# Graph-attention kernel with residual norms: vector work moved between head units, and the tail shared with GpSimd

**Profile.** The page is one execution under the profiler, slowest core; times in us unless marked ns, Lnnn a source line. Parts: engine busy times, 40 slices in busy tenths (PEclk is TensorE's granted clock), DMA queues, the critical chain, the costliest instruction groups (busy, mean ns, idle before and its releaser), DMA issues.

```text
span 241.2 us, 8076 instructions; the slowest of 8 cores (235.8 to 241.2 us)
## 1 busy us (share of the span) xinstructions
PE 190.7 (79%) x3602; PEld 179.8 (75%) x3602; DVE 190.1 (79%) x402; ACT 186.1 (77%) x176; POOL 140.4 (58%) x110
## 2 busy tenths in 40 slices
PE   8999899759949892999699799899996969860000
PEld 8697666649949892999699799899996969850000
DVE  1123846999989999999999999969819966999970
ACT  2489986999999999936999199999999993005620
POOL 1030009899999999899999999507103920755000
PEclk9966868875886888688688888888898899997555
DMA  5999999920567589964800200000000000000432
GB/s 131 266 133 66 72 88 86 145 54 3 37 54 56 39 173 114 96 55 106 226 22 3 90 3 5 3 3 5 3 3 3 4 3 5 3 3 1 153 126 82
DMA packets 7961, 15.20 MB, mean 63 GB/s; under 512 B 624, under 2 KB 5488, under 8 KB 7920
## 3 DMA queue, kind: packets, MB, share of 16 engines
q0 software_dynamic: 1152, 4.19, 23.6%
q1 hardware_dynamic: 6624, 10.16, 17.3%
q10 hardware_dynamic: 144, 0.26, 0.3%
HBM read 25.04 MB, written 2.16 MB: 113 GB/s over the span
## 4 chain that ended last, share of the span: by engine, by line
DVE 41%; ACT 26%; PE 21%; issue 6%; POOL 3%; ACTq 0%; DVEq 0%; POOLq 0%
ACT Us L405 26%; DVE Lm L628 7%; PE acc L492 6%; DVE seen L634 5%; DVE Gm L627 4%; PE acc L473 3%; PE acc L548 3%; PE acc L457 3%; DVE st L696 2%; PE acc L481 2%; DVE st L682 2%; DVE hx L664 2%; PE acc L556 2%; DVE acc L651 2%; DVE acc L661 2%
## 5 line engine op out<-in xcount | busy, mean ns | idle before, releaser
L405 ACT ACTIVATE Us<-sB,dpos 128x1024 fp8e4<-128x1024 f32 x128 | 167.9, 1443 | 13.5 <-DVE Lm L628 10.7
L559 PE MATMUL acc<-Xh,Lm 128*128 128x65 f16 x768 | 112.6, 204 | 0.0
L561 PE MATMUL acc<-Xh,Lm 128*128 128x65 f16 x768 | 112.2, 203 | 0.0
L548 PE MATMUL acc<-Xh,Gm 128*128 128x130 f16 x512 | 76.2, 247 | 15.0 <-issue 9.7
L561 PEld LDWEIGHTS acc<-Xh,Lm 128*128 128x128 fp8e4 x768 | 80.9, 105 | 0.0
L559 PEld LDWEIGHTS acc<-Xh,Lm 128*128 128x128 fp8e4 x768 | 79.7, 104 | 0.0
L551 PE MATMUL acc<-Xh,Gm 128*128 128x65 f16 x512 | 70.9, 199 | 6.6 <-DVE Lm L628 6.6
L553 PE MATMUL acc<-Xh,Gm 128*128 128x65 f16 x512 | 70.8, 200 | 0.0
L548 PEld LDWEIGHTS acc<-Xh,Gm 128*128 128x128 fp8e4 x512 | 56.4, 111 | 15.9 <-issue 14.1
L551 PEld LDWEIGHTS acc<-Xh,Gm 128*128 128x128 fp8e4 x512 | 52.0, 102 | 7.3 <-DVE Lm L628 7.2
L627 DVE TENSOR_TENSOR Gm<-Us,Mt 128x2048 uint32<-128x2048 uint32 (+1 forms) x18 | 41.3, 2295 | 14.1 <-ACT Us L405 14.0
(11 more groups left out here) (117 smaller groups left out, 230.7 us busy)
## 6 DMA issues: line engine op xcount, KB each, us to landing
Mt<-adj_cols POOLq DMA_DIRECT2D x8, 512.0 KB, 15.3
sB<-score_rows SPq DMA_DIRECT2D x6, 512.0 KB, 9.4
xT<-x_cols SPq DMA_DIRECT2D x4, 512.0 KB, 8.9
xT<-x SPq DMA_DIRECT2D x2, 1024.0 KB, 10.2
out<-xT SPq DMA_DIRECT2D x1, 1024.0 KB, 5.0
out<-xT SPq DMA_DIRECT2D x1, 512.0 KB, 4.0
out<-xT SPq DMA_DIRECT2D x2, 256.0 KB, 2.4
wc<-w_cols ACTq DMA_DIRECT2D x1, 256.0 KB, 3.8
```

Source lines behind the costliest of these rows:

```text
L405: last = nc.scalar.activation(Us[:, q, :, c], sB[:, n % SCORE_ROWS, :], ACT.Relu, bias=dpos[:, h, 4 * q + c:4 * q + c + 1], scale=BIG, sat ...
L548: nc.tensor.matmul(acc[:, bank, g:g + PAIR], upper, v[:, 0:PAIR], start=first, stop=False, skip_group_check=True)
L559: nc.tensor.matmul(acc[:, bank, l:l + E1], lower, v[:, PAIR:PAIR + E1], start=False, stop=False, skip_group_check=True)
L561: last = nc.tensor.matmul(acc[:, bank, l:l + E1], lower, v[:, PAIR + E1:2 * PAIR], start=False, stop=final, skip_group_check=True)
```

**Timings so far.**

- median of 3 runs: 241.98 us (241.52 to 242.78)
- the profiled execution's own time: 242.96 us
- its span on the slowest core (core 7): 241.2 us (cores: 235.8 to 241.2)
- busy on core 7: TensorE, VectorE, ScalarE, GpSimd: 190.7, 190.1, 186.1, 140.4 us
- granted clock, cores 0 to 5 / 6 and 7: 0.874 to 0.889 / 0.783 and 0.788
- chain that ended last, by engine: VectorE 41%, ScalarE 26%, TensorE 21%, issue 6%, GpSimd 3%
- ScalarE comparisons (L405): 128 of 1443 ns
- issue to landing of a store of 1024 / 512 / 256 KB: 5.0 / 4.0 / 2.4 us

**Computes.**

```python
# x (8, 2048, 256) f32, adj (8, 2048, 2048) in {0, 1}, H = 4 heads of HO = 64, T = 5 edge types
h = einsum('bnd,hde->bhne', x, W)
e_src = einsum('bhne,hte->bhtn', h, a_src)
e_dst = einsum('bhne,hte->bhtn', h, a_dst)
weight = sum over t of (adj == t + 1) * (e_src[t][:, None] + e_dst[t][None, :])
weight = leaky_relu(weight, 0.01)
weight = where(adj == 0, -1e9, weight)
attention = softmax(weight, axis=-1)
out = relu(attention @ h + bias) + h
out = layernorm(out, eps=1e-6) * gamma + beta        # over the 64 columns of a head
y = layernorm(x + concat_heads(out), eps=1e-5)       # over all 256 columns
```

**Change tried.** Five things are changed together. (1) In units 1 to 3, VectorE ran seven passes over the adjacency words (`look`), the largest-value reduction of the second half and the two guards; they now run spread over units 2 to 7, between the two calls of `masks`. (2) The statistics of the first half's output rows run inside unit 7 instead of after it. (3) Units 0 to 3 ("wide") used products of 130 columns for the upper mask and for the lower mask on even tiles; now the lower mask's products are all two of 65 columns, and VectorE's two operations that added the spare part are gone. (4) In the tail, GpSimd applies the last head's norm to four of the eight tiles (four operations of 128x256), and VectorE to the other four; the output statistics of the second half are taken in one pass of 256 columns instead of passes of 192 and 64. (5) ScalarE's order in the tail and the split of the last tiles change: VectorE normalises three of the last four tiles instead of two, and the last two stores hold three tiles and one instead of two and two.

```diff
@@ -119,7 +119,6 @@
         xT = sb("xT", [P, Q, KB, 512])
         xr = xT[:].rearrange("p q k i -> p (q k i)").rearrange("p (t d) -> p t d", d=D)
         low = sb("low", [P, HT, E1])
-        spares = sb("spares", [P, HT // 2, E1])
         Tt = sb("Tt", [P, TILES // 2, E1])
         We = sb("We", [P, KB, WE])
         wc = sb("wc", [P, H // 2, D])
@@ -147,7 +146,7 @@
         st = sb("st", [P, HT, 6])
         mv1 = sb("mv1", [P, UNITS, HT, 2])
         rs1 = sb("rs1", [P, UNITS, HT])
-        st2 = sb("st2", [P, HT, 12])
+        st2 = sb("st2", [P, HT, 6])
         mv = sb("mv", [P, HT, 2])
         mvt = sb("mvt", [P, HT, 2])
         mvh = sb("mvh", [P, HT, 2])
@@ -224,6 +223,7 @@
         nm_done = sem("nm_done")
         y_done = sem("y_done")
         y_last = sem("y_last")
+        lnt = sem("lnt")
         v_step = sem("v_step")
         p_step = sem("p_step")
         flag_in = sem("flag_in")
@@ -305,8 +305,8 @@
 
             store(y_done, 1, 0, HT)
             store(y_done, 2, HT, 4)
-            store(y_last, 1, HT + 4, 2)
-            store(y_done, 3, HT + 6, 2)
+            store(y_last, 1, HT + 4, 3)
+            store(y_done, 3, HT + 7, 1)
 
         @block.gpsimd
         def _(pool):
@@ -376,6 +376,13 @@
             pool.wait_ge(const_in, 16 * 3)
             for n in range(UNITS - 1):
                 head_apply(n)
+            shape = [P, 4, HO]
+            pool.wait_ge(lnt, 1)
+            v, y = hx[:, HT:HT + 4, H - 1, 0:HO], xr[:, HT:HT + 4, (H - 1) * HO:H * HO]
+            chain(G.tensor_tensor(v, v, mvh[:, 0:4, 0:1].to_broadcast(shape), ALU.subtract))
+            chain(G.tensor_tensor(v, v, rsh[:, 0:4].unsqueeze(2).to_broadcast(shape), ALU.mult))
+            chain(G.tensor_tensor(v, v, gammaB[:, (H - 1) * HO:H * HO].unsqueeze(1).to_broadcast(shape), ALU.mult))
+            G.tensor_tensor(y, y, v, ALU.add).then_inc(res, 1)
 
         @block.scalar
         def _(act):
@@ -439,16 +446,17 @@
                     if 2 <= n < 7 and q == 3:
                         head_deviation(n - 2)
             head_deviation(5)
+            deviation(mv[:, :, 1], rs2[:], var2, std2, 1, epsO)
             head_deviation(6)
-            deviation(mv[:, :, 1], rs2[:], var2, std2, 1, epsO)
+            normalise(0, 0, 6, rs2, 1)
             deviation(mvh[:, 0:4, 1], rsh[:, 0:4], varh, stdh, 1, epsH)
-            normalise(0, 0, 6, rs2, 1)
+            normalise(0, 6, 2, rs2, 1).then_inc(y_done, 1)
+            deviation(mvh[:, 4:8, 1], rsh[:, 4:8], varh, stdh, 2, epsH)
             deviation(mvt[:, 0:4, 1], rst[:, 0:4], vart, stdt, 1, epsO)
-            normalise(0, 6, 2, rs2, 1).then_inc(y_done, 1)
-            normalise(1, 0, 4, rst, 2).then_inc(y_done, 1)
-            deviation(mvh[:, 4:8, 1], rsh[:, 4:8], varh, stdh, 2, epsH)
+            normalise(1, 0, 3, rst, 2)
             deviation(mvt[:, 4:8, 1], rst[:, 4:8], vart, stdt, 2, epsO)
-            normalise(1, 6, 2, rst, 3).then_inc(y_done, 1)
+            normalise(1, 3, 1, rst, 2).then_inc(y_done, 1)
+            normalise(1, 7, 1, rst, 3).then_inc(y_done, 1)
 
         @block.tensor
         def _(pe):
@@ -552,14 +560,10 @@
                                              skip_group_check=True)
                             nc.tensor.matmul(acc[:, bank, g:g + E1], upper, v[:, E1:PAIR], start=False, stop=False,
                                              skip_group_check=True)
-                        if wide(n) and t % 2 == 0:
-                            last = nc.tensor.matmul(acc[:, bank, l:l + PAIR], lower, v[:, PAIR:2 * PAIR], start=False, stop=final,
-                                                    skip_group_check=True)
-                        else:
-                            nc.tensor.matmul(acc[:, bank, l:l + E1], lower, v[:, PAIR:PAIR + E1], start=False, stop=False,
-                                             skip_group_check=True)
-                            last = nc.tensor.matmul(acc[:, bank, l:l + E1], lower, v[:, PAIR + E1:2 * PAIR], start=False,
-                                                    stop=final, skip_group_check=True)
+                        nc.tensor.matmul(acc[:, bank, l:l + E1], lower, v[:, PAIR:PAIR + E1], start=False, stop=False,
+                                         skip_group_check=True)
+                        last = nc.tensor.matmul(acc[:, bank, l:l + E1], lower, v[:, PAIR + E1:2 * PAIR], start=False,
+                                                stop=final, skip_group_check=True)
                     if q == Q - 1:
                         last = nc.tensor.matmul(acc[:, bank, g:g + E1], ones[:], hs[:, h, :], start=False, stop=True,
                                                 skip_group_check=True)
@@ -642,11 +646,6 @@
                 dve.wait_ge(used, 8 * n + (8 if t0 + nt == HT else 6))
                 chain(V.tensor_tensor(w, lower, factors, ALU.mult))
                 if wide(n):
-                    rest = part(n, PAIR + E1, t0, nt, E1, odd=False)
-                    evens = rowf[:, h, half * HT + t0:half * HT + t0 + nt:2].unsqueeze(2).to_broadcast([P, nt // 2, E1])
-                    spare = spares[:, 0:nt // 2]
-                    chain(V.tensor_tensor(spare, rest, evens, ALU.mult))
-                    chain(V.tensor_tensor(low[:, t0:t0 + nt:2], low[:, t0:t0 + nt:2], spare, ALU.add))
                     chain(V.tensor_tensor(w, part(n, E1, t0, nt, E1), w, ALU.add))
                 chain(V.tensor_tensor(upper, upper, w, ALU.add))
 
@@ -690,16 +689,16 @@
                 dve.wait_ge(std1, n + 1)
                 V.reciprocal(rs1[:, n], rs1[:, n]).then_inc(ln1, 1)
 
-            def out_stats(half, t0, nt, i, cols):
+            def out_stats(half, t0, nt):
 
                 for t in range(t0, t0 + nt):
-                    last = V.bn_stats(st2[:, t, 6 * i:6 * i + 6], xr[:, half * HT + t, cols])
+                    last = V.bn_stats(st2[:, t, :], xr[:, half * HT + t, :])
                 chain(last)
 
-            def out_variance(t0, nt, parts, m, var_sem, value):
+            def out_variance(t0, nt, m, var_sem, value):
 
                 for t in range(t0, t0 + nt):
-                    last = V.bn_aggr(m[:, t, :], st2[:, t, 0:6 * parts])
+                    last = V.bn_aggr(m[:, t, :], st2[:, t, :])
                 last.then_inc(var_sem, 1)
                 dve.wait_ge(var_sem, value)
 
@@ -823,71 +822,76 @@
             dve.wait_ge(h_out, TILES)
             largest(0, 0, 4)
             largest(1, 4, 4)
-            largest(2, HT, HT)
             dve.wait_ge(exp_done, 3)
 
             for n in range(1, UNITS):
                 masks(n, 0)
-                if n == 1:
-                    look(1)
-                if n == 2:
+                if 2 <= n <= 4:
+                    look(n - 1)
+                if n == 4:
+                    look(4)
+                if n == 5:
+                    largest(2, HT, HT)
+                    look(5)
+                    look(6)
+                if n == 6:
                     score_guard()
-                    look(2)
-                    look(3)
-                masks(n, 2)
-                if n == 2:
-                    look(4)
-                    look(5)
-                if n == 3:
-                    look(6)
                     look(7)
                     edge_guard()
+                if n == 7:
+                    dve.wait_ge(res, 4)
+                    out_stats(0, 0, HT)
+                    out_variance(0, HT, mv, var2, 1)
+                masks(n, 2)
                 if n >= 2:
                     head_factors(n - 2)
                 unit(n - 1)
                 head_stats(n - 1)
-            dve.wait_ge(res, 4)
-            out_stats(0, 0, HT, 0, slice(0, D))
+            out_factors(0, 0, HT, mv, rs2, std2, 1)
             head_factors(6)
-            out_variance(0, HT, 1, mv, var2, 1)
 
             n, h = UNITS - 1, H - 1
             g_last = gammaB[:, h * HO:(h + 1) * HO]
-            for g, (t0, nt) in enumerate(TAIL):
-                ts = range(t0, t0 + nt)
-                evacuate(n, t0, nt)
-                if g == 1:
-                    out_factors(1, 0, t0, mvt, rst, stdt, 1)
+            def last_stats(t0, nt, value):
+
                 finish(n, t0, nt)
-                if g == 0:
-                    out_factors(0, 0, HT, mv, rs2, std2, 1)
-                for t in ts:
+                for t in range(t0, t0 + nt):
                     last = V.bn_stats(st[:, t, :], hx[:, HT + t, h, 0:HO])
                 chain(last)
-                for t in ts:
+                for t in range(t0, t0 + nt):
                     last = V.bn_aggr(mvh[:, t, :], st[:, t, :])
                 last.then_inc(varh, 1)
-                dve.wait_ge(varh, g + 1)
-                for t in ts:
-                    v = hx[:, HT + t, h, 0:HO]
-                    last = V.scalar_tensor_tensor(v, v, mvh[:, t, 0:1], g_last, ALU.subtract, ALU.mult)
-                chain(last)
-                dve.wait_ge(stdh, g + 1)
```

(44 more changed lines are left out.)

**Effect.** Faster: a run takes 3.6% less time than it did.

| | before | after |
|---|---|---|
| first chip, median (range) | 242.38 us (241.52 to 242.83) | 233.6 us (232.81 to 234.25) |
| ratio with its 95% interval | | 0.964 [0.959, 0.969] |
| second chip, median | 241.17 us | 233.84 us, ratio 0.972 [0.961, 0.984] |
| profiled execution: its time, span of the slowest core | 242.96, 241.2 us | 234.25, 232.5 us |
| spans of the 8 cores | 235.8 to 241.2 us | 228.3 to 232.5 us |

The account below looks back on a forecast made before the run. VectorE was taken to bound the kernel until about 137 us and in the tail, ScalarE between, to 201 us. Gains of 10.7 + 2.5 + 1.5 = 14.7 us, less 1.5, left 13.2: 228.8 us, range 224.5 to 234.5.

Parts of the forecast that it names:

- VectorE bounds the kernel until 137 us, ScalarE after that: Whole kernel: the chain runs through VectorE until about 137 us, ScalarE sets the pace to 201 us, VectorE the tail.
- Both stalls of ScalarE go, 10.7 us: Before about 137 us: over 10 us of VectorE work leaves units 1 to 3, removing ScalarE stalls of 5.21 and 5.53 us.
- The looks fit into VectorE's slack of units 4 to 7: Units 4 to 7: VectorE, busy 14.37 of 21 us, just fits 6 us of additions per unit.
- set 1.5 us aside: Taken off the summed gain of 14.7 us for late masks where additions don't quite fit or TensorE lags.
- The first half's statistics leave the path, 2.5 us: Behind the last masks, 212.07 to 214.90 us: 2.8 us less about 0.3 for factors now there, gain 2.5 us.
- The tail, 1.5 us net: From 214.90 to 233.0 us: about 4 us saved, 1 us lost by ScalarE's order, about 1.5 us by stores.
- The loss by ScalarE's order: In the tail: ScalarE doing three tiles before the last root gives back 1 us.
- TensorE as the strongest danger, by its clock: Behind unit 0: clock under 0.7 makes a unit over 21.4 us, the time about 243 us; slower had chance 0.02.

**Why the prediction was right in direction and 4.4 us too large.**

The kernel became 8.8 us faster (242.38 to 233.6 us, ratio 0.964); 228.8 us within 224.5 to 234.5 us had been forecast. The main cause of the gain is that work left VectorE's path in units 1 to 3, where ScalarE had waited 10.7 us for masks: 6.8 us of these waits went (10.8 to 4.0 us, median of the cores). With the looks and guards moved alone, the stretch from the evacuation of unit 0 to unit 7's last masks fell by 5.3 us (132.1 to 126.8 us, median of the cores) and the kernel took 238.34 us against 241.34 us, ratio 0.973; with the products split and the spare sums gone alone it fell by 3.8 us (240.53 us, ratio 0.990). With all parts except the move of the statistics it fell by 8.9 us, so the two add up. In the changed kernel it fell by 5.1 us. That the kernel's 8.8 us are near the 8.9 us is chance: the rest is made up by the stages behind.

Point by point:

1. **VectorE bounds the kernel until 137 us, ScalarE after that.** Right for the kernel before. ScalarE's waits of 10.3 to 10.9 us stood on every core.
2. **Both stalls of ScalarE go, 10.7 us.** Not so: 2.0 to 5.2 us of them stayed. In the kernel that leaves out looks and guards the wait was 1.1 us or less on six of eight cores and the stretch shrank by 10.6 us (132.1 to 121.5), so the mechanism was right, and the size nearly so where nothing had to be put elsewhere. What failed is the next step.
3. **The looks fit into VectorE's slack of units 4 to 7.** This is the step that failed. It compared VectorE's 14.37 us of work in a unit with 21 us and added 6 us. (They landed in units 2 to 6; unit 7 took the statistics.) But the masks were late already when unit 4 began, since VectorE had waited 5.5 to 10.2 us for TensorE's unit 1. The additions used up the time in which VectorE had caught up before: its idle time from unit 1 to the tail went from 12.7 to 14.0 us to 0.0 on six of eight cores. Taking looks and guards out of the changed kernel altogether brought it to 230.85 us and the cores' median span from 229.5 to 224.1 us. That is at most 5.4 us for them on a typical core, of which 2.9 us lie behind unit 1's evacuation; the rest is in part a shorter gap of TensorE. On the slowest cores of both kernels, each with a long gap, it is 1.9 us from unit 1's evacuation to the last masks (98.9 and 97.1 us). The prediction had set 1.5 us aside for this and for TensorE together.
4. **The first half's statistics leave the path, 2.5 us.** Near in size, by errors that cancel. The 2.7 us behind the last masks came (13.6 to 10.9 us); the statistics there had taken 3.5 us (211.44 to 214.90 us, the row that was read begins at the third of eight operations), and their factors, now in this stage, 0.6 us (206.88 to 207.51 us) instead of 0.3. What the prediction left out is that the statistics must fit ahead of the masks: they started at 193.31 us on the slowest core and held up the last masks until 196.72 us, 2.06 us after ScalarE had finished; on the eight cores 2.0 to 3.4 us. With the statistics put back, these masks started 0.13 us after ScalarE on every core, and their factors cost the tail 1.1 us. From ScalarE's last comparison to the last factors the move is worth about 2 us (31.7 to 29.6 us, median of the cores). With the looks out, the same statistics in the same place fitted and 1.37 us were left, so the hold-up, too, comes from VectorE's lateness.
5. **The tail, 1.5 us net.** Right in its sum: the time to the last factors went from 18.1 to 16.2 us, and the end behind it, for which 1.5 us had been counted, took about 0.5 us more (7.8 to 8.3 us). The parts are off, since 1.1 of the 1.9 us came with the factors of the first half's statistics: with these put back, the tail took 17.3 us. The loss by ScalarE's order is in the trace: VectorE waits 1.62 us for the last root, 0.43 us before. GpSimd's four operations were done at 216.6 us, ahead of VectorE's need for them at 218.2 us.
6. **TensorE as the strongest danger, by its clock.** The danger didn't come. In the profiled run of the changed kernel the granted clock was 0.77 to 0.81 on all cores, where it had been 0.87 to 0.89 on six of them, but in its other three runs two to four cores stood at 0.89 to 0.91; and a unit's products still fitted into 21 us at 0.81. The 256 more products cost TensorE no busy time (190.7 to 188.6 us), as counted. TensorE did set a wait, in another way: in unit 1 it has gaps of 3.1 to 3.4 us and 0.9 to 1.9 us that end 0.1 to 0.2 us after GpSimd has finished an operand, and on seven cores one in mid-sequence of 0.7 to 5.6 us. VectorE then waited for unit 1, which had been hidden before because VectorE was late itself. On the core with the longest gap ScalarE's wait was 5.2 us. In the kernel without looks the slowest core had a gap of 6.4 us, and ScalarE waited 5.6 us there, so on such a core the looks are not what the wait depends on. Shorter gaps don't order the cores as well: with 1.4 us ScalarE waited 2.0, 2.0 and 4.0 us, and without a gap 3.9 us. Starting two transfers at other times (1 MB about 8 us later, 512 KB about 20 us earlier) took the gap away, to 1.1 us or less on every core of the profiled run, and gave 1.3 us (233.84 to 232.55 us).

In sum, the waits gave 6.8 us instead of 10.7, and the time from ScalarE's last comparison to the last factors fell by 2.3 us; less 0.5 us for the end, that is 8.6 us in the medians of the cores. A later start of unit 0's evacuation, below, takes part of it back: the median span fell by 7.2 us.

On the slowest core the stretch gained only 3.1 us, the two stages behind it 2.7 and 1.7 us; it also started unit 0's evacuation 1.5 us earlier than the slowest core before, with 0.3 us lost at the end. That makes the 8.7 us between the two profiled spans. The cores differ by up to 5 us in that start in several kernels (64.0 to 69.0 us before), so the 1.5 us can't be put down to the change. The median core started 2.9 us later (64.5 and 67.3 us); neither the prediction nor a run here accounts for it, and it took part of the gain on the cores that had been fast.

What stays open: what the statistics' move is worth in the kernel's time (0.7 to 2.2 us, by comparisons across chips); which of the two transfers makes the gap; and the spread of the start over the cores, which set the slowest core in the kernel with the transfers moved.

**What to carry to other kernels.**

Idle time of an engine is slack only if it comes after that engine has caught up: ask at each hand-over how late it is, since an addition while it is late delays the next hand-over. When one lateness is removed, list the waits it had hidden (here TensorE's gaps in unit 1), because they set the new time. With a metric of the slowest of eight cores, a gap of 6 us that hits one core sets the time (without the looks the median span fell by 5.4 us and the kernel's time by 2.8 us), so read every core and not the median alone. And check what else an edit moves: here a second transfer went with the first.

**What the runs showed of the hardware.**

**A gap in TensorE's stream that goes when transfers move.** TensorE's waits in the changed kernel, core 1, 60 to 98 us:
```profile
PE acc L563 <- issue: 5.6, 1, 5.6
PE acc L556 <- issue: 3.1, 1, 3.1
PE acc L556 <- POOL Xh L335: 1.7, 1, 1.7
```
The first gap ends at the same line (L563, mid-sequence, unit 1) on seven of eight cores, 0.7 to 5.6 us long, and the profile shows no semaphore that released it. DMA packets of core 1 after, 94 to 96 us:
```profile
q0 software_dynamic: 29, 0.12, 73.1%
q1 hardware_dynamic: 25, 0.08, 18.2%
q8 instruction: 1, 0.02, 2.8%
```
A packet of the instruction queue q8 is in this window, none of q8 in the twelve us before it (82 to 94 us), and TensorE resumes at 96.47 us. On cores 0 and 7, with gaps of 1.4 us, the packet came at 88 to 90 us, and TensorE resumed at 92.19 and 91.67 us; on all seven cores it resumed within 4 us of the packet. Over the whole run this queue moved 32 packets, 0.52 MB, so about 16 KB each. The Trainium skill, "Runtime: NRT & Kernel Launch", section "Instruction fetch mechanics", says that a sequencer fetches its program by its own DMA queue in blocks of 16 KiB, mostly hidden. The packets' size agrees. That the late packet is what TensorE waited for, so that the fetch was not hidden here, is inferred from the times; shown is that the gap goes when the 1 MB and the 512 KB transfer are moved, in one profiled run of each kernel.

**VectorE and GpSimd slow each other.** Masks of the same shape, changed kernel, core 1:
```profile
149.16 3.18 DVE L632 SCALAR_TENSOR_TENSOR Lm<-Us,Mt 128x2048 uint32<-128x2048 uint32 x1
...
159.17 2.29 DVE L632 SCALAR_TENSOR_TENSOR Lm<-Us,Mt 128x2048 uint32<-128x2048 uint32 x1
```
The first began while GpSimd worked (147.17 to 150.19 us), the second had VectorE's side to itself. GpSimd's multiplication of 128x512 (L356) takes 1.05 us at 122.99 us and 2.98 us at 134.94 us, beside VectorE's masks. The Trainium skill, "SBUF — State Buffer", section "Who interferes with whom", says that the two share one port pair, and that a VectorE instruction with two inputs in SBUF contends with a GpSimd instruction that reads SBUF. The trace agrees, since both are longer when they overlap. So work moved on VectorE also changes what its other work costs, which a sum of durations leaves out.
